# First three row tiles of a fused attention and FP4 FFN kernel: the division by the softmax sums half a unit later, the output projection behind round 6

## What was changed

For tiles 0, 1 and 2 `divide` leaves the end of unit t + 12 and runs at the head of unit t + 13 on VectorE; `bias_x` and `attention_high` leave the end of GpSimd's unit t + 12 and stand between `inverse_norms` and `rotate` in unit t + 13; `attention_low` goes from the head of unit t + 13 to behind `normalise`. In the order by j (units 13 and 14) `attention_projection` goes from behind round 2 to behind round 6, ahead of the V projection. The order of loads is as it was.

```diff
+        def divided_late(t):
+
+            return t is not None and t < C2 - C0
...
-                            if j == 2:
-                                attention_projection(t1)
                             if j == 3:
                                 qk_projection(ta, t3, 0)
...
                             if j == 6:
+                                attention_projection(t1)
                                 v_projection(ta)
                                 x_transposes(tq)
...
                 first_norm(tq)
-                attention_low(t1)
+                if divided_late(t1):
+                    divide(t1)
+                else:
+                    attention_low(t1)
                 if u > ATTN:
                     rotate_sine(tb)
...
                 if u < C2:
                     normalise(tb)
+                if divided_late(t1):
+                    attention_low(t1)
                 if u - 1 != W_LAST:
                     weight_parts(earlier[1])
...
                 quantize_h(t2, 5)
-                divide(t0)
+                if not divided_late(t0):
+                    divide(t0)
                 quantize_h(t2, 6)
                 weight_parts(weights[0])
...
                     inverse_norms(tb)
+                    if divided_late(t1):
+                        bias_x(t1)
+                        attention_high(t1)
                     rotate(pool, tb)
...
-                bias_x(tx)
-                attention_high(item(u, C0))
+                if not divided_late(tx):
+                    bias_x(tx)
+                    attention_high(item(u, C0))
```

## What the kernel has to compute

```python
qkv = tokens @ qkv_w.T + qkv_b                      # 8 x 1024 x 768
q, k = _rotate(q, sin, cos), _rotate(k, sin, cos)   # then each divided by its norm
attn = jax.nn.softmax(jnp.einsum('bhqd,bhkd->bhqk', q, k) * SCALE, axis=-1)
out = jnp.einsum('bhqk,bhkd->bhqd', attn, v)
x = _layernorm(tokens + out @ out_w.T + out_b)
h = jax.nn.silu(fp4_linear(x, w_gate)) * fp4_linear(x, w_up)     # 256 -> 704
y = _layernorm(x + fp4_linear(h, w_down))                        # 704 -> 256
```

## Where the time went without the edit

| | before |
|---|---|
| median of 3 runs | 1593.87 us (1593.79 to 1595.72) |
| profiled execution | 1599.33 us, span 1597.5 us |
| granted TensorE clock, mean | 0.981 |
| TensorE matmuls busy | 1499.2 us, 94% |
| ScalarE busy | 1326.8 us, 83% |
| VectorE busy | 1234.9 us, 77% |
| GpSimd busy | 916.4 us, 57% |
| chain that ended last | PE 68%, ACT 11%, issue 8%, DVE 6%, POOL 4% |

### Profiler output for the unedited kernel

The page is one execution under the profiler, slowest core; times in us unless marked ns, Lnnn a source line. Parts: engine busy times, 40 slices in busy tenths (PEclk is TensorE's granted clock), DMA queues, the critical chain, the costliest instruction groups (busy, mean ns, idle before and its releaser), DMA issues.

```text
span 1597.5 us, 30758 instructions
## 1 busy us (share of the span) xinstructions
PE 1499.2 (94%) x10548; PEld 809.3 (51%) x10548; DVE 1234.9 (77%) x2757; ACT 1326.8 (83%) x1759; POOL 916.4 (57%) x821
## 2 busy tenths in 40 slices
PE   4689789999999999999999999999999999999886
PEld 3322235555555555555555555555555555545676
DVE  6766568878887888787887888787888787666885
ACT  2489689998998899998998899898999999999432
POOL 6756556665666666666666666666666664111222
PEclk9799999999999999999999999999999999999988
DMA  3422222223223222223223222323223221111100
GB/s 105 86 50 65 74 64 60 60 71 68 69 53 71 68 75 58 64 71 68 65 58 71 68 73 56 66 73 67 57 66 71 68 63 54 39 39 41 48 30 14
DMA packets 235243, 99.27 MB, mean 62 GB/s; under 512 B 158544, under 2 KB 226256, under 8 KB 235088
## 3 DMA queue, kind: packets, MB, share of 16 engines
q1 hardware_dynamic: 234656, 96.45, 24.1%
q10 hardware_dynamic: 432, 0.85, 0.2%
HBM read 38.01 MB, written 25.69 MB: 40 GB/s over the span
## 4 chain that ended last, share of the span: by engine, by line
PE 68%; ACT 11%; issue 8%; DVE 6%; POOL 4%; SPq 1%; DMA 1%; ACTq 0%; POOLq 0%; DVEq 0%
PE bank L429 29%; PE pv L421 20%; PE scores L406 13%; ACT prob L692 8%; PE bank L439 3%; POOL rnorm L1228 3%; PE scores L429 1%; DVE x_v L866 1%; DVE rot_c L935 1%; ACT qk L718 1%; PE bank L436 1%; ACT xT_hi L700 1%; DMA osum<-inverse_sums 1%; DVE xT_lo L890 1%; DMA prob<-in_qkv_wT 0%
## 5 line engine op out<-in xcount | busy, mean ns | idle before, releaser
L692 ACT ACTIVATE prob<-scores 128x1024 f32<-128x1024 f32 x1024 | 994.3, 1026 | 103.5 <-PE scores L406 99.0
L421 PE MATMUL pv<-prob,vbuf 128*32 128x512 f32 x4096 | 503.7, 605 | 0.5
L1228 POOL TENSOR_TENSOR rnorm<-ssqc,mhalf 128x32 f32<-128x32 f32 x64 | 355.3, 5551 | 5.4
L406 PE MATMUL scores<-qT,kT 64*128 64x512 f16 x2048 | 332.3, 384 | 20.8 <-ACT prob L692 18.6
L1270 POOL TENSOR_TENSOR ve<-mv,epsb 128x1 f32<-128x1 f32 x128 | 60.0, 469 | 399.8 <-DVE mv L974 307.0
L406 PEld LDWEIGHTS scores<-qT,kT 64*128 64x128 f16 x2048 | 80.7, 93 | 349.3 <-ACT prob L692 236.3
L421 PEld LDWEIGHTS pv<-prob,vbuf 128*32 128x32 f32 x4096 | 104.5, 109 | 247.3 <-issue 243.1
L260 POOL TENSOR_TENSOR qk<-rot_c,qk 128x512 f16<-128x512 f32 x112 | 130.4, 1185 | 156.8 <-ACT qk L718 156.8
L429 PE MATMUL bank<-wgu_hi,xqT_hi 128*128 128x352 f32 x456 | 168.4, 369 | 0.0
L429 PE MATMUL bank<-wgu_hi,xqT_lo 128*128 128x352 f32 x456 | 147.1, 323 | 0.0
L429 PE MATMUL bank<-wgu_lo,xqT_hi 128*128 128x352 f32 x456 | 147.0, 322 | 0.0
(11 more groups left out here) (124 smaller groups left out, 2922.8 us busy)
## 6 DMA issues: line engine op xcount, KB each, us to landing
attn_outT<-osb SPq DMA_DIRECT2D x64, 256.0 KB, 2.0
xT_s<-in_xT SPq DMA_DIRECT2D x64, 128.0 KB, 2.2
oraw<-attn_outT SPq DMA_DIRECT2D x128, 64.0 KB
osum<-inverse_sums SPq DMA_DIRECT2D x128, 64.0 KB
xb<-in_x SPq DMA_DIRECT2D x64, 128.0 KB, 2.6
out<-y SPq DMA_DIRECT2D x64, 128.0 KB, 2.4
h<-in_gate_up_w SPq DMA_DIRECT2D x11, 128.0 KB, 2.1
kT<-qk SPq DMA_TRANSPOSE x64, 3.2
```

The source lines that it names most:

```text
L406: last = pe.matmul(scores[:, p, ab, :], kT[rows, k_pair + p, j * P:(j + 1) * P], qT[rows, q_pair + p, :], start=True, stop=True, tile_posi ...
L421: last = pe.matmul(pv[r:r + 2 * HD, :], values, prob[:, (a * KB + j) % 3, hh, :], start=j == 0, stop=j == KB - 1, tile_position=(0, r))
L692: act.activation(prob[:, (a * KB + j) % 3, 2 * p:2 * p + 2, :], scores[:, p, :, :], ACT.Exp, scale=SM_SCALE).then_inc(S["act_exp"], 1)
L1228: pool.tensor_tensor(rnorm[:, t % 2, :], ssqc[:], mhalf[:].broadcast_to([P, 2 * H]), ALU.pow)\
```

## On the chip

Run time stayed within half a per cent, down by 0.28%.

| | before | after |
|---|---|---|
| median, runs of both taken together | 1596.51 us (1592.82 to 1599.03, 20 runs) | 1592.24 us (1589.3 to 1596.12, 20 runs) |
| profiled execution | 1599.33 us, span 1597.5 us | 1590.49 us, span 1588.7 us |
| granted TensorE clock, mean | 0.981 | 0.988 |

The ratio is 0.9972, with a 95% interval of 0.9964 to 0.998: faster by 0.28%, some 4.5 us of 1596. The forecast was 9 us. (The runs before the change that the forecast went by had a median of 1593.87 us; in the larger set that median is 2.6 us higher, so differences are compared here, not times.

A forecast was written before the change was run, and what follows sets the result against it. TensorE and ScalarE were taken to bound this stretch together. 12.8 (stops) + 2.5 (slow matmuls) - 4 (given back in units 13 and 14) - 2.3 (projection) = 9 us less: 1584.5 us, between 1579.5 and 1589.

The forecast's parts named there:

- The stops of TensorE for the weight tile go: Heads of units 13 and 14, end of 14: TensorE's three waits for `wgu_lo` go, 12.8 us won.
- This unit keeps 2 to 2.5 of its 4.75 us: Unit 13: `h_e` comes near 172 instead of 174.02 us, behind the moved transfer wait, so only part is won.
- About 2.5 us of slow matmuls: Behind TensorE's three stops: PV groups taking 1.94 instead of 1.06 us speed up, about 2.5 us won.
- The projection behind round 6 costs 2.3 us: Units 13 and 14: its residual precedes the query/key bias the V projection needs, exposing 1 to 1.2 us in each.
- GpSimd's two operations before `rotate` are covered: GpSimd, ahead of `rotate`: the two operations moved there are hidden, with no cost in the sum.
- The rival: ScalarE stops through `h_e` as long as TensorE did; projection costs 2.3 us: 1596.2 us. Within 0.2%: 0.05; slower: 0.03.

## Looking back

### Why the prediction was wrong

The forecast was 9 us less, 1584.5 us, between 1579.5 and 1589 (9 us below the 1593.87 us that it went by is 1584.87 us). Measured were 1592.24 us and some 4.5 us less, by its interval 3.2 to 5.7 us. The direction held, and the waits that were to go went; half of the gain did not come, and most of what is missing is one step.

- **The stops of TensorE for the weight tile go (12.8 us).** They did: 0.4 us is left.
- **"This unit keeps 2 to 2.5 of its 4.75 us": this step failed.** The prediction saw that VectorE's wait for the attention rows would move to the head of unit 13, ahead of the weight's quantization, and put ScalarE's step on that weight near 172 us; it came at 171.71. But it took the 2.3 us by which the step comes earlier as won. Before the change TensorE restarted at 169.43, and ScalarE found its input ready when it came to the step at 174.02, so the step held nobody. After it, TensorE ran two rounds ahead, then ScalarE and TensorE both stood for the step (4.08 and 4.94 us). The last scores before the old stop and the first of rounds 3 and 4 on TensorE, before and after the change:

```profile
164.29 0.39 PE L406 MATMUL scores<-qT,kT 64*128 64x512 f16 x2
...
175.44 0.39 PE L406 MATMUL scores<-qT,kT 64*128 64x512 f16 x2
...
177.97 0.39 PE L406 MATMUL scores<-qT,kT 64*128 64x512 f16 x2
```

```profile
163.68 0.39 PE L410 MATMUL scores<-qT,kT 64*128 64x512 f16 x2
...
173.09 0.61 PE L410 MATMUL scores<-qT,kT 64*128 64x512 f16 x2 [4.94 <-ACT prob L695]
...
177.62 0.39 PE L410 MATMUL scores<-qT,kT 64*128 64x512 f16 x2
```

  Round 3 began 2.35 us earlier, of which some 0.9 us is the projection that no longer stands ahead of it. At half clock from there, TensorE began round 4 only 0.35 us earlier, less than the 0.61 us by which the changed kernel's run had been ahead in unit 12 already. By then nothing was left. Between round 4 and the V projection the projection now stands, with a wait of 1.12 us behind it; so unit 13, from one V projection to the next, was 1.62 us longer (26.09 against 24.47 us). **This is the main cause of the missing gain: VectorE's wait for the transfer, moved ahead of the weight's step, stopped TensorE for 4.94 us where the old wait had stopped it for 4.75 us.** Moving the division behind the quantization alone made that unit 20.50 us and the kernel 1586.56 us (ratio 0.9947); with the rows loaded earlier (used 2.63 us behind the start of unit 12's V projection in place of 7.37) and the division left in place, 20.19 us and 1584.95 us (0.9939). Split by unit, the forecast's terms come to about 1.9, 2.5 and 4.5 us won in units 13, 14 and 15 (an estimate from the three waits of 4.75, 4.36 and 3.71 us in the trace before); the trace has -1.62, 2.43 and 3.06. Unit 13 is 3.5 of the 5.1 us missing there, unit 15 the rest.
- **"About 2.5 us of slow matmuls" go: overstated.** Behind the wait ahead of round 3 TensorE was as slow as behind the old one: eight PV matmuls took 1.94 us again, and the granted clock of the changed kernel fell from 1.00 to 0.50, the lower of its two levels, 1.2 in place of 2.4 GHz (before the change it was 0.55 from 169.4 to 173.2 us):

```profile
core 0: us, PE busy (x), PEclk, DMA share, GB/s
162.00:168.20 6.20, 5.92 (x44) 1.00 0.52 146
172.80:177.60 4.80, 4.51 (x15) 0.50 0.02 3
177.60:190.00 12.40, 11.28 (x78) 1.00 0.36 76
```

  The Trainium skill, "TensorE: Matmul & The Clock Gate", section "What's actually happening", has an idle TensorE at half rate; the row agrees, with 4.94 us of standing still ahead of it. Only the stops at the head and the end of unit 14 gave their slow stretch back: PV matmuls took 1.07 us for eight at its head (1.93 us before the change) and 1.93 us for sixteen at its end (3.50 us).
- **The projection behind round 6 costs 2.3 us: the waits were right, their price was not.** The two waits of 1.12 us are in the trace, 2.24 us. But such terms don't add while another wait sets the unit: with the projection one round earlier and nothing else, the kernel took 1592.69 us, no less than with the change, as ScalarE's wait in unit 14 grew from 0.51 to 2.41 us. Only with the division behind the weight's quantization as well did the earlier projection shorten the three units, by 3.0 us in the trace.
- **"GpSimd's two operations before `rotate` are covered": not in units 14 and 15.** In unit 14 ScalarE waited 1.38 us for the rotated rows (0.60 us before the change), with VectorE 1.16 us behind GpSimd's `rotate`. In unit 15 the two operations, and the low part that in this one unit stands ahead of the normalisation, left ScalarE waiting 1.65 us (not at all before the change) and TensorE 1.39 us behind it. With both put behind in unit 15, ScalarE still waited 0.96 us; that unit was 0.71 us shorter and the next 0.73 us longer, where VectorE waited 2.16 us for the next rows in place of 1.43; the kernel took 1595.06 us, no better.
- **The rival, that ScalarE stops for as long as TensorE did, got a price but too small a chance.** In unit 13 that is what happened (4.08 us on ScalarE for the 4.75 us on TensorE). In unit 14 it was 0.51 us, as VectorE found the rows there when it came to the division (at 190.81, without a wait); unit 15 has no weights.

### What to carry to other kernels

When a wait for a transfer is moved in an engine's order of instructions, list what now stands behind it there, and compare each with the time at which its consumer needs it in the new order: a step that comes 2 us earlier is not 2 us won if it held nobody before. Look at the other end too, at what the transfer itself was queued behind: here the better place was SyncE's order, where a weight load that waited for a transpose held back the loads of the rows. And a pair of waits in one unit is not a sum: take the one that ends last, then look again.

### What the runs showed that was not expected

The row loads were late because of SyncE's queue, not of the memory: a group of two weight loads took 6.53 us to be issued in unit 12 and 12.71 us in unit 13, and the store and the loads left SyncE only behind it. Issued ahead of the second weight load, the rows were used at 161.31 in place of 167.16 us; that kernel's run was 1.11 us ahead in unit 12 already, so the order is worth 4.7 us of it.

The other surprise is that taking away TensorE's three waits by one swap on VectorE, 12.8 us in the trace, was worth about 0.1% (1594.34 us, ratio 0.999, interval 0.998 to 1.0): ScalarE stood 10.5 us for its input in their place.
